# A state-space layer on 8 cores: order of the first loads, softplus from Abs, Exp and Ln, 16 slots of weighed decays, 4 banks of own decays

**Profiler page.** The page is one execution under the profiler, slowest core; times in us unless marked ns, Lnnn a source line. Parts: engine busy times, 40 slices in busy tenths (PEclk is TensorE's granted clock), DMA queues, the critical chain, the costliest instruction groups (busy, mean ns, idle before and its releaser), DMA issues.

```text
span 82.7 us, 1156 instructions; the slowest of 8 cores (80.1 to 82.7 us)
## 1 busy us (share of the span) xinstructions
PE 55.9 (68%) x254; PEld 35.5 (43%) x254; DVE 58.9 (71%) x106; ACT 41.6 (50%) x70; POOL 47.3 (57%) x42
## 2 busy tenths in 40 slices
PE   1994000799999961889997991335408899995950
PEld 0251000578889840234342430223307567893640
DVE  2340026295789639999499999799799899998340
ACT  0710007212185795178499999787043676582000
POOL 4505004981009198999999996000299999990000
PEclk9999999999999999999999999985555555599999
DMA  0959980000000255555555551000000000000002
GB/s 0 134 178 269 194 278 33 0 0 0 0 4 0 82 192 192 200 193 187 187 192 192 192 191 46 0 0 0 0 4 0 0 0 8 0 0 0 0 0 63
DMA packets 6168, 6.64 MB, mean 80 GB/s; under 512 B 433, under 2 KB 5426, under 8 KB 6162
## 3 DMA queue, kind: packets, MB, share of 16 engines
q1 hardware_dynamic: 5600, 6.11, 23.4%
q10 hardware_dynamic: 562, 0.46, 3.6%
HBM read 2.25 MB, written 0.13 MB: 29 GB/s over the span
## 4 chain that ended last, share of the span: by engine, by line
PE 39%; DVE 20%; issue 13%; DMA 12%; ACT 5%; POOL 4%; ACTq 1%; DVEq 1%; POOLq 0%
DMA xt<-x_seq 12%; PE ps L783 9%; PE ps L709 6%; PE ps L817 5%; DVE hs L637 5%; POOL hs L352 4%; DVE dbu L626 3%; DVE weighed L587 3%; PE ps L704 2%; DVE hs L644 2%; ACT ps L409 2%; PE ps L729 2%; PE ps L740 2%; PE ps L749 2%; PE ps L845 2%
## 5 line engine op out<-in xcount | busy, mean ns | idle before, releaser
L637 DVE TENSOR_TENSOR_SCAN hs<-ps,dbu 128x512 f32<-128x512 f32 x16 | 18.7, 1208 | 1.5 <-DVE dbu L626 0.7
L338 POOL TENSOR_TENSOR dbu<-dtu,b_all 128x1024 f32<-128x1024 f32 x8 | 18.6, 2350 | 0.3 <-POOL dtu L332 0.3
L783 PE MATMUL ps<-weighed,lead_b 128*8 128x256 f32 x64 | 14.5, 379 | 3.2 <-DVE weighed L587 3.2
L817 PE MATMUL ps<-ident,hs 128*128 128x128 f32 x56 | 11.5, 354 | 6.3 <-DVE hs L644 5.6
L409 ACT ACTIVATE ps<-dts,aneg 128x510 f32<-128x510 f32 x16 | 10.7, 683 | 6.8 <-DVE hs L637 6.8
L395 ACT ACTIVATE decay<-ps,aexp 128x512 f32<-128x512 f32 x16 | 10.0, 686 | 4.8 <-DVE weighed L587 4.4
L817 PEld LDWEIGHTS ps<-ident,hs 128*128 128x128 f32 x56 | 8.1, 182 | 9.1 <-issue 9.1
L352 POOL TENSOR_TENSOR hs<-hs,c_all 128x512 f32<-128x512 f32 x9 | 11.1, 1275 | 0.0
L783 PEld LDWEIGHTS ps<-weighed,lead_b 128*8 128x8 f32 x64 | 5.4, 89 | 11.2 <-issue 4.2
L587 DVE TENSOR_TENSOR weighed<-decay,ps 128x512 f32<-128x512 f32 x16 | 9.9, 676 | 0.0
L704 PE MATMUL ps<-xnT,wa_s 128*128 128x256 f32 (+1 forms) x4 | 2.3, 670 | 7.9 <-ACT xnT L369 7.9
(11 more groups left out here) (127 smaller groups left out, 102.8 us busy)
## 6 DMA issues: line engine op xcount, KB each, us to landing
b_all<-b_rows SPq DMA_DIRECT2D x16, 128.0 KB
c_all<-c_rows SPq DMA_DIRECT2D x16, 128.0 KB
wd_s<-wd SPq DMA_DIRECT2D x1, 528.0 KB, 9.6
wt_s<-wt ACTq DMA_DIRECT2D x1, 256.0 KB, 5.2
wf_s<-wf SPq DMA_DIRECT2D x1, 256.0 KB, 9.9
wp_s<-wp SPq DMA_DIRECT2D x1, 256.0 KB, 8.4
wz_s<-wz SPq DMA_DIRECT2D x1, 256.0 KB, 8.2
rows_f_s<-rows_f SPq DMA_DIRECT2D x1, 240.0 KB, 10.2
```

Of the source, the lines that this page charges most:

```text
L338: pool.tensor_tensor(dbu[:, n, :, :], dtu[:, :, :].unsqueeze(1).broadcast_to([P, 2, NH, T]), b_all[:, n, :].unsqueeze(2).broadcast_to([P, ...
L637: v.tensor_tensor_scan(flat(hs[:, n, :, :]), ps[:, DECAY_BANK[n % len(DECAY_BANK)], :], flat(dbu[:, n, :, :]), 0.0, ALU.mult, ALU.add).the ...
L783: mm = pe.matmul(ps[0:GROUP, STATE[g], 0:DI], lead_b[:, a, n * GROUP:(n + 1) * GROUP], weighed[:, n % W_SLOTS, a * DI:(a + 1) * DI], start ...
L817: mm = pe.matmul(ps[:, Y_T, at:at + P], src[:, j, a * P:(a + 1) * P], ident[:, :], is_transpose=True, start=first and at == 0, stop=last, ...
```

**Starting point.**

| | before |
|---|---|
| median of 2 runs | 84.08 us (84.02 to 84.14) |
| profiled execution | 84.27 us |
| its span, slowest core | 82.7 us (cores 80.1 to 82.7) |
| mean granted clock of PE by core | 0.812 to 0.896 |
| busy, of the span | PE 68%, DVE 71%, ACT 50%, POOL 57% |
| chain that ended last | PE 39%, DVE 20%, issue 13%, DMA 12% |
| PE's granted clock from 56 to 68 us | 0.50 |

**Computes.**

```python
xn = layernorm(x)                                  # x: 4 x 512 x 128, f32
xz = xn @ W_in; x_in, z = split(xz)                # 256 channels each
u = silu(causal_conv4(x_in) + conv_b)
B, C = split(u @ W_x)                              # 16 states each
dt = softplus(u @ W_dt + b_dt)
h = exp(dt * A) * h + dt * u * B                   # A = -exp(A_log), 16 states a channel
y = (sum_n h_n * C_n + u * D) * silu(z)
s = y @ W_out
g = silu(quant_linear(gelu(quant_linear(xn, w_fc, b_fc)), w_proj, b_proj))   # blocks of 32, 3 bits
out = x + s * g
```

**Patch.**

- Loads: the own half of x is now second on ACT's queue, ahead of `wt`; `wd` moves from SyncE's queue to ACT's. The two biases of the gate are no longer loaded to 96 partitions and split in three bf16 parts: they are rows in f32, multiplied with `ones_row`.
- The Silu table is loaded after the two copies to `xnT`, and not before. VectorE takes the statistics of the own half before it normalises the leading one. The second half's taps, the steps of the weights' quantisation and the rounding of xn (now on GpSimd) are put in another order.
- Softplus is max(v, 0) + ln(1 + exp(-|v|)): Abs, Exp and Ln on ScalarE, maximum and sum on VectorE. `b_rows` is projected and copied after it.
- `weighed` has 16 slots, which lie in `hs`; `decay` has 4 and not 3. `first` is made on ScalarE alone, `first_x` is gone; `lefts` and `ham` lie in PSUM.
- The own decays have four banks and not three, C has one and not two. The 16 `state` steps are cut in two by `turn_left(0)` and the gate's first matmuls. DVE multiplies states 0 to 4 with C later (WEIGH_OUT), and PE adds one state more outside the transposed bank.

The diff, cut to its core:

```diff
-OWN_STATES = (0, 1, 2, 3, 4, 14, 15)
+C_PAIRS = ((0, 1), (2, 3), (4,), (14, 15))
+OWN_STATES = tuple(n for pair in C_PAIRS for n in pair)
...
-E_SLOTS, W_SLOTS = 3, 6
-LEFT_A_DVE, LEFT_A_PE, LEFT_B_DVE = 12, 9, 5
-WP_DVE, WP_PE, C_DVE = 7, 5, 1
-HID_DVE = 4
-SKIP_ACT, HQ_ACT, Z_PE = 6, 9, 4
-C_ACT = {4: 2, 8: 3}
+TURNED = NS - 3
+E_SLOTS = 4
+LEFT_A_DVE, LEFT_B_DVE = 13, 6
+WP_PE, WP_DVE = 3, 7
+HID_DVE = 3
+WEIGH_OUT = {4: 0, 5: 1, 7: 2, 8: 3, 9: 4, 14: 14}
+GELU_ACT, SKIP_ACT, HQ_ACT = 3, 9, 14
+C_ACT = {4: 0, 8: 1, 10: 2, 13: 3}
...
+        weighed = hs[:, :, :, :].rearrange("p n h t -> p n (h t)")
...
-        DECAY_BANK = (6, 3, 7)
-        C_BANK = (2, 0)
-        Y_T, Y, Z, CSZ = 1, 1, 4, 3
+        LEFT = (3, 4)
+        DECAY_BANK = (6, 0, 2, 3)
+        C_BANK = 7
+        Y_T, Y, Z, CSZ = 1, 1, 4, 6
         O = (4, 0)
+        lefts = [ps[:, bank, T:T + NS].rearrange("p (h n) -> p h n", h=NH) for bank in (1, 4)]
+        ham = ps[:, 1, T + 2 * NS:T + 2 * NS + TB * HID // QB]
...
             sp.dma_start(wa[:, :], wa_d).then_inc(ld_wa, 16)
-            sp.dma_start(wd[:, :], wd_d).then_inc(ld_wd, 16)
             sp.dma_start(wf[:, :], wf_d).then_inc(ld_wf, 16)
-            sp.dma_start(rows_f[:, :], rows_f_d.broadcast_to([BIAS, f_width])).then_inc(ld_rows_f, 16)
             sp.dma_start(wp[:, :], wp_d).then_inc(ld_wp, 16)
...
+            quantise(0, wf)
+            pool.wait_ge(s_xn, 2 * TB)
+            pool.wait_ge(s_xmg, 1)
+            pool.tensor_tensor(blocks(xsum[:, :]), blocks(own_xn), spread(xmg[:, :]), ALU.add).then_inc(s_xsum, 1)
+            pool.wait_ge(s_xsum, 1)
+            pool.tensor_tensor(blocks(flat(xq[:, :, :])), blocks(xsum[:, :]), spread(xmg[:, :]),
+                               ALU.subtract).then_inc(s_xq, 1)
+            pool.wait_ge(ld_wp, 16)
+            quantise(1, wp)
...
             act.dma_start(rows[:, :], rows_d).then_inc(ld_rows, 16)
+            act.dma_start(xt[:, TB:2 * TB, :], x_v[1]).then_inc(ld_x[1], 16)
             act.dma_start(wt[:, :], wt_d).then_inc(ld_wt, 16)
-            act.dma_start(xt[:, TB:2 * TB, :], x_v[1]).then_inc(ld_x[1], 16)
+            act.dma_start(wd[:, :], wd_d).then_inc(ld_wd, 16)
...
-            act.activation(eps[:, 2:3], eps[:, 0:1], ACT.Silu).then_inc(s_warm, 1)
...
+            act.activation(eps[:, 2:3], eps[:, 0:1], ACT.Silu).then_inc(s_warm, 1)
...
-            act.activation(eps[:, 2:3], eps[:, 0:1], ACT.Softplus).then_inc(s_warm, 1)
+            act.activation(aexp[:, :], a_log, ACT.Exp).then_inc(s_aexp, 1)
+            def log_part(part, pieces, whole):
+                for dst, src, bias in pieces:
+                    act.activation(dst, src, ACT.Abs, bias=bias).then_inc(s_abs, 1)
+                act.wait_ge(s_abs, 1 if part == 0 else 1 + NH)
+                act.activation(whole, whole, ACT.Exp, scale=-1.0).then_inc(s_spe, 1)
+                act.wait_ge(s_spe, part + 1)
+                act.activation(whole, whole, ACT.Ln, bias=1.0).then_inc(s_ln, 1)
             act.wait_ge(p_dt_lead, 1)
-            act.activation(dts_lead[:, :, :], ps[:, DT_LEAD[0]:DT_LEAD[0] + TB, 0:DI], ACT.Softplus).then_inc(s_dts_lead, 1)
-            for j in range(NH):
-                act.wait_ge(p_dt, j + 1)
-                act.activation(dts[:, j, :], ps[:, DT[j], 0:T], ACT.Softplus,
-                               bias=b_dt[:, j:j + 1]).then_inc(s_dts, 1)
-            act.activation(aexp[:, :], a_log, ACT.Exp).then_inc(s_aexp, 1)
+            log_part(0, [(soft_lead[:, :, :], ps[:, DT_LEAD[0]:DT_LEAD[0] + TB, 0:DI], 0.0)], soft_lead[:, :, :])
+            act.wait_ge(p_dt, NH)
+            log_part(1, [(soft[:, j, :], ps[:, DT[j], 0:T], b_dt[:, j:j + 1]) for j in range(NH)], soft[:, :, :])
...
-            act.wait_ge(s_first_x, 1)
-            act.activation(first[:, :, :], first_x[:, :, :], ACT.Exp).then_inc(s_first, 1)
-            act.wait_ge(s_dts, NH)
+            act.activation(aneg[:, :], aexp[:, :], ACT.Copy, scale=-1.0).then_inc(s_aneg, 1)
             act.wait_ge(s_aneg, 1)
+            act.wait_ge(s_dts, 1)
+            for j in range(NH):
+                act.activation(first[:, j, :], aneg[:, :], ACT.Exp, scale=dts[:, j, 0:1]).then_inc(s_first, 1)
...
-            act.wait_ge(s_c_rows, 1)
-            own_decay(0)
-            act.wait_ge(s_left, 1)
-            own_decay(1)
...
+            for n, (left_by, count) in enumerate(((s_c_rows, 1), (s_decay, NS), (s_weighed, NS), (s_lefts, 1))):
+                act.wait_ge(left_by, count)
+                own_decay(n)
+            for n in range(len(DECAY_BANK), NS):
+                if n == GELU_ACT + 1:
+                    act.wait_ge(p_fc, TB)
+                    for k in range(TB):
+                        act.activation(hid[:, k, :], ps[:, FC[k], :], ACT.Gelu).then_inc(s_hid, 1)
+                    act.wait_ge(s_hid, TB)
...
+            stats(0)
             variance(0)
+            stats(1)
...
-            tap(0, 0)
+            for back in range(TAPS):
+                tap(0, back)
+            v.wait_ge(ld_wf, 16)
+            weight_steps(0, wf)
+            v.wait_ge(p_in, 2)
+            for back in range(TAPS):
+                tap(1, back)
...
+            rounder(xam[:, :], xmg[:, :]).then_inc(s_xmg, 1)
+            v.wait_ge(ld_wp, 16)
+            weight_steps(1, wp)
...
+            v.wait_ge(s_ln, 1)
+            v.wait_ge(p_dt_lead, 1)
+            v.scalar_tensor_tensor(dts_lead[:, :, :], ps[:, DT_LEAD[0]:DT_LEAD[0] + TB, 0:DI], 0.0, soft_lead[:, :, :],
+                                   ALU.max, ALU.add).then_inc(s_dts_lead, 1)
...
+            v.wait_ge(p_dt, NH)
+            for j in range(NH):
+                v.wait_ge(s_abs, 2 + j)
+                link(v.tensor_scalar(soft_max[:, j, :], ps[:, DT[j], 0:T], b_dt[:, j:j + 1], 0.0, ALU.add, ALU.max))
...
+            v.wait_ge(s_ln, 2)
+            v.tensor_tensor(dts[:, :, :], soft_max, soft[:, :, :], ALU.add).then_inc(s_dts, 1)
...
+            v.wait_ge(p_b, 1)
+            v.tensor_copy(b_rows[:, :], ps[:, B_ROWS, 0:T]).then_inc(s_b_rows, 1)
             def weigh(n):
                 v.wait_ge(s_decay, n + 1)
-                if n >= W_SLOTS:
-                    v.wait_ge(p_state, n - W_SLOTS + 1)
-                v.tensor_tensor(weighed[:, n % W_SLOTS, :], decay[:, n % E_SLOTS, :], ps[:, DTU, :],
+                v.tensor_tensor(weighed[:, n, :], decay[:, n % E_SLOTS, :], ps[:, DTU, :],
                                 ALU.mult).then_inc(s_weighed, 1)
...
-                    v.wait_ge(s_dts, NH)
-                    v.wait_ge(s_aneg, 1)
-                    v.tensor_tensor(first_x[:, :, :], dts[:, :, 0:1].broadcast_to([P, NH, NS]),
-                                    aneg[:, :].unsqueeze(1).broadcast_to([P, NH, NS]), ALU.mult).then_inc(s_first_x, 1)
...
+            enter(0)
+            carried(0, slice(0, GROUP // 2))
             for n in range(LAST):
+                if n == GROUP // 2:
+                    carried(0, slice(GROUP // 2, GROUP))
+                if n == GROUP:
+                    enter(1)
+                    carried(1, slice(0, GROUP))
...
+                if n in WEIGH_OUT:
+                    weigh_out(WEIGH_OUT[n])
...
-            project_rows(B_ROWS, wxb, p_b)
...
+            turn_weights(0)
+            pe.wait_ge(s_xq, 1)
+            turn(ps[:, FFN_T, :].bitcast(BF16)[:, HID:], [xq[:, k, :] for k in range(TB)]).then_inc(p_xqT, 1)
...
-            pe.wait_ge(s_dts, NH)
+            project_rows(B_ROWS, wxb, p_b)
+            pe.wait_ge(s_dts, 1)
             project_rows(C_ROWS, wxc, p_c)
...
-            for n in range(NS):
+            for n in range(GROUP):
                 state(n)
...
-                if n == LEFT_A_PE:
-                    pe.wait_ge(s_wqT, 2)
-                    turn_left(0)
+            turn_left(0)
+            pe.wait_ge(s_b_rows, 1)
+            for k in range(TB):
+                pe.matmul(ps[:, FC[k], :], ones_row[:, :], b_fc, start=True, stop=False)
+                pe.matmul(ps[:, FC[k], :], xqT[:, k, :], wqT[:, 0, :], start=False, stop=True).then_inc(p_fc, 1)
+            for n in range(GROUP, NS):
+                state(n)
```

More of the change, by code:

```diff
@@ L81, in build_program @@
     wz_d = nc.dram_tensor("wz", [P, z_width], F32, kind="ExternalInput").ap()
-    rows_d = nc.dram_tensor("rows", [1, DTB], F32, kind="ExternalInput").ap()
-    rows_f_d = nc.dram_tensor("rows_f", [1, f_width], F32, kind="ExternalInput").ap()
+    rows_d = nc.dram_tensor("rows", [1, r_width], F32, kind="ExternalInput").ap()
     out_d = nc.dram_tensor("out", [T, DM], F32, kind="ExternalOutput").ap()
@@ L102, in build_program @@
         wz = sb("wz_s", [P, z_width])
-        rows = sb("rows_s", [1, DTB])
-        rows_f = sb("rows_f_s", [BIAS, f_width])
-        rows_p = sb("rows_p", [BIAS, f_width], BF16)
+        rows = sb("rows_s", [1, r_width])
         win = wa[:, a_at["w_in"]]
@@ L117, in build_program @@
         wout = wz[:, z_at["w_out"]].rearrange("p (h n) -> p h n", h=NH)
```

(169 more changed lines are left out.)

64 lines of the change are left out of this document (20 added, 44 removed).

**After the run.** The edit saved 11.0% of the run time.

| | before | after |
|---|---|---|
| median | 84.08 us (10 runs) | 74.94 us (11 runs) |
| ratio after to before | | 0.890, 95% interval 0.886 to 0.894 |
| profiled execution | 84.27 us | 76.51 us |
| its span by core | 80.1 to 82.7 | 71.2 to 74.9 |
| mean granted clock of PE by core | 0.812 to 0.896 | 0.885 to 0.953 |

What follows compares the result with a forecast made beforehand. Two touched stretches were taken to lie on the path: the front, with TensorE's work in line behind the first convolution, and VectorE's weighing. The sum was 84.1 - 7.4 - 4.0 = 72.7 us, range 70.0 to 76.5.

Steps and rivals of the forecast that it cites:

- the front: Start to first convolution: with both halves of x first on their queues, convolution starts at about 8.8 us; 7.4 us gained.
- the tail: End of the kernel, after the scans: TensorE's tail keeps its length, so nothing is put in the sum.
- the weighing: First weighed product to first scan: with 16 slots and without waits, about 12 us and not 16.8; 4.0 us gained.
- the scans: Scans, 1.2 us each, and their weighings stay on VectorE and fill the rest as before; no gain in the sum.
- Softplus: First convolution to first decay: loses one of two table loads, gains five short passes and a VectorE sum; counted as 0.
- the feared swap of tables: In softplus: Exp and Ln swap tables, four more loads, 5.1 us; part of the slower case of 89 us, chance 0.02.
- a late copy of b_rows: In the weighing: b_rows is copied later and GpSimd's products with it, cutting the gain from 4.8 to 4.0 us.

**Why the prediction was right, and where its steps missed.**

The forecast was 72.7 us, with a range to 76.5; 74.94 us was measured, a ratio of 0.890 (0.886 to 0.894). Direction and range held, but four terms of the sum were off: the front gained 3.4 us less than forecast and the tail lost 3.2 that were put at nothing, while the weighing gained 1.6 more and the scans 1.7. That the sum came as near as 2.2 us is in part luck.

The main cause, in two halves. First, the own half of x heads its queue, so TensorE's first convolution starts 4.0 us earlier (10.91 and not 14.93 us, median of the cores); with the order of loads alone changed, the kernel before fell from 85.45 to 80.33 us. Second, VectorE goes from its first product to its first scan in 11.2 us and not 16.8, because nothing makes it wait: 16 slots let TensorE do other work in the middle of the states, TensorE's and ScalarE's work is put in an order that fits that, and small operations no longer wait for GpSimd. With six slots put back alone the stage took 16.8 us again and the kernel 80.75 us (79.92 at the least) where the kernel before took 83.37.

**The front, 7.4 us forecast, 4.0 measured.** The mechanism was right and the size was off, in three places. The start was read on core 1, where the own half landed last of all (its statistics start at 11.91 us, the median is 10.35), and the convolution's 16.69 is the chain's mark, 16.49 on the timeline: from the median of 14.93 to the forecast 8.8 it is 6.1 us and not 7.9. The load of the own half was reckoned to land at 4.5 to 5 us; its statistics start at 6.65. And the way from there to the convolution, put at about 3.6 to 3.9 us (4.87 less a table load), took 4.26. On core 0 the own half landed as forecast (statistics at 4.60), and the convolution still started at 9.53. On core 5 the last step of it was the leading half: its normalisation now comes after the own half's statistics (7.8 us, where it was at 5.2 before), its transposes and first product run when the own half is already there, and the convolution stands behind them. That this order costs the difference was read from the traces and not tried alone.

**Softplus, 0 forecast, 0.1 measured.** From the convolution to the first decay it is 13.1 us before and 13.0 after: one table load of 1.28 us less, four more passes on ScalarE (0.63 us each) and four short ones on VectorE (two of 0.69 us, two that took 0.87 together), part of them beside each other. The trace shows a single table load of 1.28 us for Abs, Exp and Ln. The Trainium skill, page "ScalarE: Activation LUTs", section "Table sets: the hidden batching unit", has Exp and Ln together in one set; this trace agrees, with one load at 18.75 us and no other before Gelu's on core 5. So the feared swap of tables, 5.1 us, did not come.

**The weighing, 4.0 us forecast, 5.6 measured, and for half the reason.** It was said that six slots held VectorE up, together with small operations beside GpSimd. The slots did not: with 16 slots alone the kernel before had a ratio of 0.998 (0.992 to 1.004). Their worth comes in the changed kernel, with the new order of TensorE's work: with six slots put back it took 0.969 of the kernel before (0.959 by its two shortest runs), with 16 slots 0.890. The small operations were rightly seen but overlap with other waits: moved alone they gave 0.983 (0.974 to 0.993), because VectorE then waited 2.5 to 3.8 us for TensorE to turn the weights and 3.0 us for an own decay that stood behind Gelu's two table loads. Put back in the changed kernel they cost about 1.6 us, and 0.6 of that lies ahead of the first product: the 0.5 us that the changed kernel gains between its first decay and its first product comes from `aneg`, and no term of the forecast had it. The 0.8 us taken off for a late copy of b_rows did not fall in this stage: GpSimd starts its products 3.0 us late, and the first scan doesn't wait for them.

**The scans, 0 forecast, 1.7 us gained.** Before, scan 2 waited 0.4 us (core 1) or 1.3 us (core 0) for own decay 2, which stood behind Gelu; with four decays made ahead the four first scans run back to back in 4.57 us. But from the start of the first scan to the end of the last it is 26.2 us before and 25.7 after, so only 0.5 us were gained in the scans. The other 1.2 us is a change of order at their end: before, VectorE had three products left after its last scan (2.0 us), now one (0.8), while the copy `yT` of the summed states, which the end waits for, started at 74.00 us and waited for none of the three.

**The tail, "keeps its length" forecast, 3.2 us lost.** This step failed. By the end of VectorE's last product the loss is 3.2 us, by that of GpSimd's, for which the copy `yT` of the summed states waited before, it is 1.7 (6.2 us to the end of the last `res` before, 7.9 after). Three differences of medians add up to the 3.2. GpSimd ends its last product 0.5 us before VectorE's last and not 1.9: 1.4 us. From there to `yT` it is 1.9 us and not 0.9: TensorE waited for hqT, the input of the gate's second product (1.8 us on core 5), had eight states to add, and ran part of them at half the clock (1.2 GHz). On core 5 the eight took 5.33 us, with a granted clock of 0.55 and 0.59 from 60 to 64 us; at the clock of 1.00, in the changed kernel with hqT copied two own decays earlier, six took 2.94, so that eight would take 3.9 (an estimate). On all eight cores the last of them ended after GpSimd's last product, on core 5 1.3 us after it. With hqT copied earlier and nothing else changed, this was otherwise on one core only, the one that kept the full clock, and there it is 2.8 us from GpSimd's last product to `yg` and not 4.6; the kernel took 74.99 us, 0.878 of the kernel before, with no interval. And from `yT` to `yg`, the product with silu(z), it is 3.2 us and not 2.3: one more matmul of 0.86 us, for the state that is now added in the untransposed bank. So TensorE is what the end waits for, and GpSimd comes next, as on that one core: from its first `dbu` to its last product it works almost without a gap, 33.5 us (30.14 to 63.66 on core 5), and it began 3.0 us late for want of b_all. What an earlier b_all would give was not tried.

**What to carry to other kernels.**

A buffer count is worth something only with the order of work that it permits: the same 16 slots gave nothing in the old order and, by the shortest runs and the stage alike, over 5 us in the new one. A wait that is removed alone often turns into the wait behind it, so count for each engine what it would wait for next before a saving is put in the sum. Read the start of a sum on the median core and not on the one that came last. And where work is packed tighter, look at what then ends last: an engine that had slack before may now be late in the tail.

**What the runs showed of the hardware.**

- Small VectorE operations that worked on SBUF alone lasted until the GpSimd instruction then running ended: `first_x` at 34.71 us where GpSimd's product ended at 34.63, the first addition to `dbu` (128x8) at 48.60 where its seventh product ended at 48.54 (32.31 + 7 x 2.32; core 1 before). That addition took 2.40 us there, 0.17 with one operand in PSUM and 1.43 in SBUF again, while products and scans with one operand in PSUM kept 0.61 and 1.21 us beside the same GpSimd work. `aneg`, with a single SBUF input, waited too (1.21 us); the reduction of `hid` from SBUF to PSUM (128x1024) did not, with 1.20 us beside GpSimd's products (core 5 after) and 1.21 with GpSimd idle (core 1 before). The Trainium skill, page "SBUF — State Buffer", section "🔬 SBUF: two separate sides", states an exclusive lock on a shared pair of ports that is held for a whole instruction, when VectorE has two SBUF inputs, against a GpSimd instruction that reads SBUF, or is in a two-port mode; the rows of `first_x` and of the additions agree, and which mode `aneg` ran in no row shows. The changed kernel has one such wait in its new front: the two normalisations of the own half took 1.29 us on core 5 (0.60 before), beside `wk` at 9.08.
- With both halves of x near the head of two queues the engines were busy and moved little at first. These are the DMA rows of the page after (slices of 1.87 us: busy share of the DMA engines in tenths, and GB/s):

```profile
DMA  0799960000000000555555555553000000000002
GB/s 0 170 72 287 328 199 13 0 0 0 0 4 0 0 0 7 200 185 191 192 192 191 190 192 192 192 191 139 7 0 0 0 9 0 0 0 0 0 0 70
```

In the third slice the engines are as busy as in the two after it, and move 72 GB/s against 287 and 328. Before, with one half at the head, the page has a slice as busy with 134 GB/s. The tile of x comes in rows of 512 B, the weights in rows of 1 to 4 KB. Whether the rows' size is the reason was not tried.
